# Replacing the next batch's context by thirds, with its low parts on VectorE alone, in layers 2 and 3 of a cross-attention kernel

## The diff under test

- `cx` is replaced by thirds of four chunks: TensorE signals (`pv_part`) after the first and the second third of tile 6's weighted sum, ScalarE rounds thirds 0 and 1 during that sum and third 2 after it, behind `o_low`.
- All low parts of `cx` and `ct` are VectorE's; GpSimd did two thirds of `cx` and one of `ct`. For `cx`, thirds 0 and 1 come in tile 6 before the output row, third 2 in tile 0 of the next batch between the second row maximum and the second low probabilities.
- `extra` and `rinv` get one column per tile, and `pbq` is one product per layer behind the loop.

```diff
@@ -127,9 +127,9 @@
         mx4 = sb("mx4", [P, 4])
         negm = sb("negm", [P, 1])
         rowsum = sb("rowsum", [P, 1])
-        extra = sb("extra", [P, 1])
+        extra = sb("extra", [P, GT])
         total = sb("total", [P, 1])
-        rinv = sb("rinv", [P, 1])
+        rinv = sb("rinv", [P, GT])
         lbq = sb("lbq", [P, GT])
         pbq = sb("pbq", [P, GT])
         o_low = sb("o_low", [P, D])
@@ -211,7 +211,7 @@
 
             "wo_hi", "wo_lo", "os_hi", "os_lo", "y_done",
 
-            "ct_hi", "ct_lo_v", "ct_lo_p", "cx_hi", "cx_lo_p", "cx_lo_v",
+            "ct_hi", "ct_lo", "cx_hi", "cx_lo", "pv_part",
             "q_hi", "q_lo", "scores", "red", "neg_ready", "exp_done", "sum_ready", "pb_ready", "rinv_ready",
             "tr", "p_hi", "p_lo", "pv", "o_low_ready", "o_ready", "o_t", "o_back",
             "w_hi", "w_lo", "dk_ready", "prod_ready", "u_ready", "oh_hi", "oh_lo", "dv_ready",
@@ -437,12 +437,10 @@
             def load_context(i, b):
                 bc = (i - 1) * B + b
                 wait_apart(sp, s["ct_hi"], 3 * bc)
-                wait_apart(sp, s["ct_lo_v"], 2 * bc)
-                wait_apart(sp, s["ct_lo_p"], bc)
+                wait_apart(sp, s["ct_lo"], 3 * bc)
                 load_raw_t(i, b)
                 wait_apart(sp, s["cx_hi"], 3 * bc)
-                wait_apart(sp, s["cx_lo_p"], 2 * bc)
-                wait_apart(sp, s["cx_lo_v"], bc)
+                wait_apart(sp, s["cx_lo"], 3 * bc)
                 load_raw(i, b)
 
             for i in (1, 2):
@@ -591,28 +589,6 @@
             normalise(B - 1)
             drain(pool, 2)
 
-            def split_ct(r, b):
-
-                bc = r * B + b
-                pool.wait_ge(s["ct_hi"], 3 * bc + 2)
-                v = slice(SB, 2 * SB)
-                pool.tensor_tensor(ct[:, 1, :, v], raw_t[:, :, v], f(ct[:, 0, :, v]), ALU.subtract)\
-                    .then_inc(s["ct_lo_p"], 1)
-
-            def split_cx(r, b):
-                bc = r * B + b
-                for k in (0, 2):
-                    v = slice(GRP * k, GRP * (k + 1))
-                    pool.wait_ge(s["cx_hi"], 3 * bc + k + 1)
-                    pool.tensor_tensor(cx[:, v, D:2 * D], raw[:, v, :], f(cx[:, v, 0:D]), ALU.subtract)\
-                        .then_inc(s["cx_lo_p"], 1)
-
-            def run(r):
-                split_cx(r, 0)
-                with pool.Fori(0, B - 1) as b:
-                    split_ct(r, b + 1)
-                    split_cx(r, b + 1)
-
             def norm(n):
                 pool.wait_ge(s["ln_dve"], LN_V * n + 3)
                 pool.tensor_tensor(rs4, rs4, mhalf[0:QC, 0:NQ // QC], ALU.pow).then_inc(s["ln_pow"], 1)
@@ -638,8 +614,6 @@
                     norm(i - 1 if kind == "a" else 2)
                 for n in range(NS - 1):
                     step(n, 0, n)
-                if kind == "a":
-                    split_ct(i - 1, 0)
                 step(NS - 1, 0, NS - 1)
                 if kind == "a":
                     whole_h(i - 1, V[f"o{i}"])
@@ -650,7 +624,6 @@
             for i in (1, 2):
                 step_splits("a", i, H, A_BASE[i])
                 drain(pool, 3 * i)
-                run(i - 1)
                 drain(pool, 3 * i + 1)
                 step_splits("o", i, H, O_BASE[i])
                 drain(pool, 3 * i + 2)
@@ -845,10 +818,7 @@
                     pe.wait_ge(s["exp_done"], gg)
                 if t == 0:
                     pe.wait_ge(s["ct_hi"], 3 * bc + j + 1)
-                    if j == 1:
-                        pe.wait_ge(s["ct_lo_p"], bc + 1)
-                    else:
-                        pe.wait_ge(s["ct_lo_v"], 2 * bc + 1 + j // 2)
+                    pe.wait_ge(s["ct_lo"], 3 * bc + j + 1)
                 v = slice(SB * j, SB * (j + 1))
                 q = QBUF[t]
                 for e in range(DH):
@@ -888,14 +858,14 @@
                         pe.wait_ge(s["p_lo"], 3 * gg + c // GRP + 1)
                         if t == 0:
                             pe.wait_ge(s["cx_hi"], 3 * bc + c // GRP + 1)
-                            if c // GRP == 1:
-                                pe.wait_ge(s["cx_lo_v"], bc + 1)
-                            else:
-                                pe.wait_ge(s["cx_lo_p"], 2 * bc + 1 + c // GRP // 2)
+                            pe.wait_ge(s["cx_lo"], 3 * bc + c // GRP + 1)
                     pe.matmul(ps[:, 6, :], pt[0:n, 0, c, :], cx[0:n, c, :], start=c == 0, stop=False,
                               skip_group_check=True)
                     mm = pe.matmul(ps[:, 6, 0:D], pt[0:n, 1, c, :], cx[0:n, c, 0:D], start=False,
                                    stop=c == CH - 1, skip_group_check=True)
+                    if t == TILES - 1 and c in (GRP - 1, 2 * GRP - 1):
+
+                        mm.then_inc(s["pv_part"], 1)
                 mm.then_inc(s["pv"], 1)
 
             def batch(r, b, last):
@@ -1184,13 +1154,17 @@
                         act.wait_ge(s["scores"], r * 3 * GT + 3 * TILES * b - 2 + j)
                     act.activation(ct[:, 0, :, v], raw_t[:, :, v], ACT.Copy).then_inc(s["ct_hi"], 1)
 
-            def split_cx(r, b):
+            def split_cx(r, b, thirds):
                 bc = r * B + b
-                act.wait_ge(s["raw_in"], 32 * (B + bc + 1))
-
-                if not isinstance(b, int):
-                    act.wait_ge(s["pv"], r * GT + TILES * b)
-                for k in range(3):
+                for k in thirds:
+                    if k == 0:
+                        act.wait_ge(s["raw_in"], 32 * (B + bc + 1))
+                    if not isinstance(b, int):
+
+                        if k < 2:
+                            act.wait_ge(s["pv_part"], 2 * (bc - 1) + k + 1)
+                        else:
+                            act.wait_ge(s["pv"], r * GT + TILES * b)
                     v = slice(GRP * k, GRP * (k + 1))
                     act.activation(cx[:, v, 0:D], raw[:, v, :], ACT.Copy).then_inc(s["cx_hi"], 1)
 
@@ -1205,9 +1179,10 @@
                 gg = r * GT + g
                 logit = lbq[:, bass.ds(g, 1)]
 
+                wait_apart(act, s["neg_ready"], gg + 1)
+                act.activation(extra[:, bass.ds(g, 1)], logit, ACT.Exp, bias=negm[:, :])
+
                 act.wait_ge(s["rinv_ready"], gg)
-                wait_apart(act, s["neg_ready"], gg + 1)
-                act.activation(extra[:, :], logit, ACT.Exp, bias=negm[:, :])
 
                 act.wait_ge(s["tr"], 3 * gg)
                 src = ps[:, 0:3, 0:SB]
@@ -1239,19 +1214,21 @@
                         softmax(r, g + 1)
                     if t == TILES - 2 and not last:
                         split_ct(r, b + 1, (2,))
+                    if t == TILES - 1 and not last:
+                        split_cx(r, b + 1, (0, 1))
                     act.wait_ge(s["pv"], gg + 1)
                     act.wait_ge(s["rinv_ready"], gg + 1)
 
                     act.wait_ge(s["o_ready"], r * (GT + 1) + g + 1)
-                    act.activation(o_low[:, :], ps[:, 6, D:2 * D], ACT.Copy, scale=rinv[:, :])\
+                    act.activation(o_low[:, :], ps[:, 6, D:2 * D], ACT.Copy, scale=rinv[:, bass.ds(g, 1)])\
                         .then_inc(s["o_low_ready"], 1)
-                    if t == 6 and not last:
-                        split_cx(r, b + 1)
+                    if t == TILES - 1 and not last:
+                        split_cx(r, b + 1, (2,))
 
             def run(r):
                 split_q(r, 0, 0)
                 split_q(r, 1, 1)
-                split_cx(r, 0)
+                split_cx(r, 0, range(3))
                 softmax(r, 0)
                 with act.Fori(0, B - 1) as b:
                     batch(r, b, False)
@@ -1507,18 +1484,18 @@
 
             def split_ct(r, b):
                 bc = r * B + b
-                for j in (0, 2):
+                for j in range(3):
                     v = slice(SB * j, SB * (j + 1))
                     dve.wait_ge(s["ct_hi"], 3 * bc + j + 1)
                     dve.tensor_tensor(ct[:, 1, :, v], raw_t[:, :, v], f(ct[:, 0, :, v]), ALU.subtract)\
-                        .then_inc(s["ct_lo_v"], 1)
-
-            def split_cx(r, b):
-
-                v = slice(GRP, 2 * GRP)
-                dve.wait_ge(s["cx_hi"], 3 * (r * B + b) + 2)
+                        .then_inc(s["ct_lo"], 1)
+
+            def split_cx(r, b, k):
+
+                v = slice(GRP * k, GRP * (k + 1))
+                dve.wait_ge(s["cx_hi"], 3 * (r * B + b) + k + 1)
                 dve.tensor_tensor(cx[:, v, D:2 * D], raw[:, v, :], f(cx[:, v, 0:D]), ALU.subtract)\
-                    .then_inc(s["cx_lo_v"], 1)
+                    .then_inc(s["cx_lo"], 1)
 
             def split_q(r, t, g):
                 gg = r * GT + g
@@ -1546,12 +1523,9 @@
                 dve.wait_ge(s["exp_done"], gg + 1)
 
                 dve.wait_ge(s["o_ready"], r * (GT + 1) + g + 1)
-                dve.tensor_tensor(total[:, :], rowsum[:, :], extra[:, :], ALU.add).then_inc(s["sum_ready"], 1)
```

(21 more changed lines are left out.)

## What the kernel has to compute

```python
def _cross_attention(q_in, kv_in, wq, bq, wk, bk, wv, bv, wo, bo, bias_k, bias_v):
    # q_in (8, 56, 256), kv_in (8, 1500, 256): the context; H = 16 heads of K = 128
    qh = (q_in @ wq + bq).reshape(b, q_len, H, K)
    kh = (kv_in @ wk + bk).reshape(b, t, H, K)
    vh = (kv_in @ wv + bv).reshape(b, t, H, K)
    kh = jnp.concatenate([kh, jnp.broadcast_to(bias_k, (b, 1, H, K))], axis=1)
    vh = jnp.concatenate([vh, jnp.broadcast_to(bias_v, (b, 1, H, K))], axis=1)
    logits = jnp.einsum('bqhk,bthk->bhqt', qh, kh) / jnp.sqrt(K)
    weights = jax.nn.softmax(logits, axis=-1)
    ctx = jnp.einsum('bhqt,bthk->bqhk', weights, vh).reshape(b, q_len, H * K)
    return ctx @ wo + bo
```

## The kernel as it stood

| | |
|---|---|
| median of 3 runs | 1904.28 us (1902.22 to 1908.08) |
| profiled execution | 1910.16 us, its span 1908.4 us, granted clock 0.962 |
| TensorE busy | 1722.0 us, 90% |
| VectorE busy | 1255.7 us, 66% |
| ScalarE busy | 1016.6 us, 53% |
| GpSimd busy | 476.9 us, 25% |
| chain that ended last | TensorE 66%, VectorE 6%, issue 5%, ScalarE 3%, GpSimd 1% |
| 140 us inside the loop of layer 3 (1430 to 1570) | TensorE busy 137.96, VectorE 89.88, ScalarE 74.38, GpSimd 16.31; clock 1.00 |

### Its profile

One profiled execution on the slowest core, in us unless ns is written; L12 is line 12 of the kernel. 1 busy time (PEld: TensorE's weight loads), 2 busy tenths in 40 slices (PEclk: granted clock), 3 DMA queues, 4 the chain that ended last, 5 costly groups with the idle time before them and its releaser, 6 DMA issues.

```text
span 1908.4 us, 32668 instructions
## 1 busy us (share of the span) xinstructions
PE 1722.0 (90%) x9942; PEld 1471.8 (77%) x9942; DVE 1255.7 (66%) x2517; ACT 1016.6 (53%) x1857; POOL 476.9 (25%) x333
## 2 busy tenths in 40 slices
PE   3798888896699999999999987899999999999896
PEld 2677777785578888888888866778888888888775
DVE  5577777776776666576666656956667656666574
ACT  2476666665355555555555545545555555545452
POOL 4446665531440110110110114511011011011032
PEclk8799999998799999999999988999999999999998
DMA  7776676662240110110110112421011011010021
GB/s 231 187 170 171 165 178 167 172 147 65 78 145 1 64 64 5 59 64 32 32 64 32 33 36 67 100 90 65 2 63 64 28 36 64 32 32 1 2 68 54
DMA packets 114096, 149.50 MB, mean 78 GB/s; under 512 B 25640, under 2 KB 99880, under 8 KB 114024
## 3 DMA queue, kind: packets, MB, share of 16 engines
q1 hardware_dynamic: 112680, 142.42, 27.0%
q10 hardware_dynamic: 1344, 6.19, 1.0%
HBM read 108.28 MB, written 3.42 MB: 59 GB/s over the span
## 4 chain that ended last, share of the span: by engine, by line
PE 66%; DVE 6%; issue 5%; ACT 3%; POOL 1%; DMA 1%; DVEq 0%; PEld 0%; SPq 0%; ACTq 0%; PEldq 0%; POOLq 0%
PE ps L895 16%; PE ps L662 10%; PE ps L664 10%; PE ps L663 10%; PE ps L897 8%; PE ps L865 7%; PE ps L876 1%; DVE neg L1434 1%; ACT prob L1079 1%; PE ps L744 1%; DVE pt L1364 1%; POOL cx L631 1%; PE ps L761 1%; DMA ar<-in_wk 1%; DVE rr L1560 0%
## 5 line engine op out<-in xcount | busy, mean ns | idle before, releaser
L895 PE MATMUL ps<-cx,rr 128*128 128x512 f32 x1344 | 484.7, 403 | 15.7 <-DVE rr L1560 13.9
L1230 ACT ACTIVATE rr<-ps 128x512 fp32r<-128x512 f32 x336 | 198.9, 598 | 351.8 <-PE ps L865 351.8
L897 PE MATMUL ps<-cx,rr 128*128 128x256 f32 x1344 | 374.8, 279 | 0.0
L895 PEld LDWEIGHTS ps<-cx,rr 128*128 128x128 f32 x1344 | 252.4, 188 | 74.5 <-issue 19.3
L662 PE MATMUL ps<-ct,rr 128*128 128x500 f32 x672 | 281.7, 419 | 6.6 <-ACT ar L1214 6.6
L1560 DVE TENSOR_TENSOR rr<-ps,rr 128x512 fp32r<-128x512 f32 x336 | 231.5, 690 | 56.2 <-ACT rr L1230 40.7
L664 PE MATMUL ps<-ct,rr 128*128 128x500 f32 x672 | 262.4, 390 | 0.0
L663 PE MATMUL ps<-ct,rr 128*128 128x500 f32 x672 | 261.4, 389 | 0.0
L1582 DVE SCALAR_TENSOR_TENSOR o_row<-ps,rinv,o_low 128x256 f32<-128x256 f32 x112 | 54.1, 483 | 309.8 <-ACT o_low L1246 309.8
L897 PEld LDWEIGHTS ps<-cx,rr 128*128 128x128 f32 x1344 | 253.9, 189 | 0.0
L1534 DVE TENSOR_REDUCE mx<-ps 128x1 f32<-128x500 f32 x336 | 226.8, 676 | 13.0 <-PE ps L664 5.6
(11 more groups left out here) (185 smaller groups left out, 3200.9 us busy)
## 6 DMA issues: line engine op xcount, KB each, us to landing
raw_t<-in_ctx_t SPq DMA_DIRECT2D x24, 1500.0 KB, 6.4
k<-khl SPq DMA_DIRECT2D x192, 187.5 KB
raw<-in_ctx SPq DMA_DIRECT2D x24, 1408.0 KB
raw<-stat_scratch ACTq DMA_DIRECT2D x7, 750.0 KB, 3.9
ar<-in_wq SPq DMA_DIRECT2D x32, 128.0 KB, 3.6
ar<-in_wk SPq DMA_DIRECT2D x32, 128.0 KB, 3.9
ar<-in_wv SPq DMA_DIRECT2D x32, 128.0 KB, 2.3
ar<-in_wo SPq DMA_DIRECT2D x32, 128.0 KB, 2.1
```

What stands on the lines that cost most here:

```text
L895: pe.matmul(ps[:, 6, :], pt[0:n, 0, c, :], cx[0:n, c, :], start=c == 0, stop=False, skip_group_check=True)
L897: mm = pe.matmul(ps[:, 6, 0:D], pt[0:n, 1, c, :], cx[0:n, c, 0:D], start=False, stop=c == CH - 1, skip_group_check=True)
L1230: act.activation(pt[:, 0, GRP * k:GRP * (k + 1), :], ps[:, 3 + k, :].rearrange("p (c q) -> p c q", q=P), ACT.Copy)\
```

## Measured

The kernel now needs 1.0% less time.

The kernel after took 1886.39 us (median of 5 runs, 1885.67 to 1886.85), the kernel before 1904.51 us (5 runs, 1902.22 to 1911.19): 18.1 us less, ratio 0.9895 with a 95% interval of 0.9874 to 0.9917. The direction was forecast, the size was not: 11 us were expected.

What follows compares the result with a forecast made beforehand. TensorE was taken to set the time in the loops, gapless except one wait per batch: about 0.8 us gained over 14 batches, 11 us, with about zero outside the loops, giving 1893 us, range 1888 to 1901.

Steps and rivals of the forecast that it cites:

- The wait at the batch's end: Batch boundary: TensorE's first weighted matmul waits about 1.0 us for VectorE's low probabilities; gain about 0.8 us per batch, 14 batches.
- the 0.1 to 0.3 that was forecast: New batch's first tile: low probabilities 1 and 2 reach TensorE about when wanted, which leaves 0.1 to 0.3 us.
- is all the change can win there: Loops over batches: TensorE runs without a gap except once per batch, so only those waits, 13.9 us, can be won.
- The product once per layer removes only slack: Loops: moving VectorE's one-column product from every tile to once per layer was claimed to gain no time.
- together about zero: Outside the loops: minus 2.3 us in layer 2's norm, some 1 us more per layer ahead of the first projection.
- The first term: Layer 2's norm: GpSimd's context third leaves GpSimd, beside which the diagonal product took 7.62 us; minus 2.3 us.
- The strongest other side, 1921 us: Batch starts: third low part delays remaining low probabilities and next maximum by 1.2 us, 14 times; slower was given 0.05.

## Afterwards

### Why the time fell by more than was predicted

The kernel took 1886.39 us, 18.1 less than before; 11 less, 1893 us, were forecast, with 1888 as the lower end. The main cause of the gain: the next context is now replaced while the last weighted sum still runs, and all its low parts are VectorE's. With the change's last part alone (a column of `extra` and `rinv` per tile, one product per layer) the kernel took 1900.24 us, beside 1906.26 for the kernel before, and the two loops over batches 1133.56 us in the profiled execution, where the kernel before took 1137.59; with the whole change the loops took 1121.17. So 12.4 us of the loops' 16.4 are the replacement's: 11.3 from the first weighted sum of a layer to its last, 0.8 for each of the 14 batch boundaries, and 1.1 ahead of layer 2's first sum, for a reason that was not looked into. The other 4.0 of the loops come with the columns, mostly through addresses in SBUF, and some 1.7 us were won outside the loops. The forecast had the first of these terms, the 11.3 us, alone.

1. **The wait at the batch's end, forecast at 0.8 us per batch, 11 us in all.** Right in mechanism and in size: 11.3 us. The first weighted matmul of a batch stood idle for 0.99 us before and not at all after. The fifth now waits 0.19, within the 0.1 to 0.3 that was forecast, for low probabilities that VectorE makes only behind the last third's low part (1.22 us). In the size there is some luck, as either idle time understates its cost. By the starts of the matmuls the first wait cost some 1.26 us and the second 0.55, so a usual boundary won 0.7; before the last batch of each layer, where the second wait is missing, it was 1.1.

2. **Where in it the gain lies.** It needs both halves. With all low parts on VectorE but the context replaced only behind the sum, the loops took 1131.47 us: 10.3 of the 12.4 us are lost. With the thirds replaced early but two of three low parts on GpSimd, the kernel took 1922.88 us, slower than before. In that run an addition of two single columns took 1.68 us beside GpSimd's low part, where it takes 0.16 alone, and VectorE's own third 2.57 instead of 1.21. This is what the Trainium skill says in "SBUF — State Buffer", section "Who interferes with whom": a VectorE instruction with two SBUF inputs contends with a GpSimd instruction that reads SBUF, and the one that comes second blocks until the first is done. The trace agrees, down to the output row, which has one input in PSUM and took its usual 0.47 us beside the same GpSimd work. In the kernel before, the one held up was the one-column product, 2.34 us in place of 0.16. Taking that product out of the tile did not help there: VectorE's third was then held up in its place, 2.58 us, and the wait stayed (13.8 us of idle time in place of 13.9).

3. **The step that failed: that this wait "is all the change can win there".** This put the time outside the range; with 4 us more it would have been about 1890, inside it. TensorE was taken to be at its floor wherever it showed no gap. It was not: 55 of 112 weighted sums of the kernel before ran in a slower rhythm, 3.97 us in place of 3.89, with no wait inside them, and tiles stood 9.84 us apart in place of 9.77. The mean of a group (403 ns) hid it; the spacing of the tiles, in the same trace, would have shown it. In the kernel after, 3 sums are slow. What ended it: with the whole change but the product put back into every tile the sums stayed fast (1 slow), so the product is not the cause; with the columns used and nothing else changed 13 were slow; and with the columns only laid out, column 0 used alone, every instruction as before, 12 were slow, the loops took 1134.29 us in place of 1137.59, and the kernel 1900.23 us beside 1905.12 (ratio 0.9967, 0.9947 to 0.9987). What changes there is where `extra`, `rinv` and the small tiles behind them lie. Which of them matters, and why, stays open. The counts of slow sums and the lengths of the loops are from one profiled execution of each kernel, and the kernel before scattered more from run to run (1899.3 to 1917.4 in 45 runs) than the one after (1885.7 to 1886.9 in 5).

4. **"The product once per layer removes only slack" was wrong in the new order.** In a usual tile VectorE has time for it. At the batch's end it stands between the reciprocal and the row maximum, on the chain to the low probabilities: with the product back in every tile the fifth matmul waited 0.47 us in place of 0.19, and the loops took 4.0 us more. The kernel's median was only 0.7 us higher, so the cost is shown for the loops of one profiled execution and not for the whole kernel. The forecast's sum had no such product in that chain, as the change has none, so its 0.8 us per batch held.

5. **Outside the loops, "together about zero": off by some 2 us.** The forecast was 2.3 us less in layer 2's norm, where a GpSimd low part of the context goes, and 1.0 more in each layer for an extra one on VectorE. The first term held: the diagonal product in that norm took 4.96 us in each of the four kernels without that GpSimd work and 7.62 in the four with it. The stretch of layer 2 from the norm's first matmul to the start of the loop fell from 63.4 to 61.25 us, 2.66 us less for the product and some 0.5 given back by the extra third on VectorE, where 1.0 was forecast. TensorE's waits for the low parts of layer 2's first product were 0.3 us in all before and 1.0 after, which agrees. In layer 3 the same stretch took 63.71 us before and 62.65 after, but 61.1 to 61.3 in three kernels with the code of before there and 60.4 in two with the new code, so more than the change acts on it; what, is not shown. So the two terms together took off 1 to 3 us, where zero was forecast.

6. **The strongest other side, 1921 us, did not come.** It had the last third's low part delay every batch by its whole 1.2 us. That part did push the second low probabilities back by its 1.2 us, but most of that was time VectorE had in hand, since the first two thirds had been done by then: TensorE stood idle for 0.19 us. With these two behind the sum it was 0.66 at the same place.

### What to carry to other kernels

Before a buffer's replacement is moved forward, look at which engine will then be busy beside which: the same early start won 12 us in the loops with the work on VectorE alone, and with two of three low parts left on GpSimd the kernel was 17 us slower than before. Read a "fully busy" engine by the spacing of equal pieces of work, not by its busy share or a mean: two spacings for the same tile mean that there is something to win. Read the cost of a wait by that spacing too, as the idle time shown was 0.99 us where 1.26 were lost. And when a change adds or resizes tiles, run once with the new layout and the old instructions, as otherwise an effect of 0.3% from addresses is booked on the idea.

### What the runs showed of the hardware that was not expected

- The same instructions at other SBUF addresses left 12 slow weighted sums (about 3.97 us each in place of 3.89) where there had been 55, and the kernel took about 5 us less. A slow sum is slow throughout: its pairs of matmuls follow each other in 361, 349 and 350 ns in turn, where those of a fast one take 350 and 343.
- With two of three low parts on GpSimd, TensorE waited 1.9 us or more at 12 batch boundaries, and behind 9 of them the mean granted clock of the next 6 us was 0.72; behind waits of 1.0 us, in the kernel before, it was 1.00. The loops of that kernel took 1158.67 us, 37.5 more than with all low parts on VectorE. Of these, 23.8 are idle time before the long matmuls (27.5 us in its page, 3.7 after), and some 14 the nine sums behind those waits that took 5.5 us each in place of 3.9.
- An addition of 128 x 1 values on VectorE took 1.68 us beside GpSimd's work on 128 x 1024, ten times its usual 0.16.
